# Gathers and scatters of two groups in one run: the last layer of a graph network on GpSimd

## The chip, the core and the metric

The kernel runs on one core of one Trainium2 chip. The metric is the device time of one execution in microseconds (us); lower is better. Three runs of the kernel before took 20184.65, 20187.51 and 20190.29 us, median 20187.51 us.

## The reference, cut to what matters

Four layers of message passing over the same graph: 12500 nodes of 32 floats, 400000 edges (src, dst), sorted by dst. After each layer the nodes are x = layernorm(x + layer(x)). Layers 0 to 2 each gather x[src] for every edge and sum messages into dst. The last layer, the one that is changed, sums messages in both directions:

```
def _mlp(h, W1, b1, W2, b2):
    return relu(relu(h @ W1 + b1) @ W2 + b2)
past, future = edge_index[0], edge_index[1]
x_past, x_future = x[past], x[future]
flow_fwd = _mlp(concatenate([x_future, x_past, edge_attr]), W1f, b1f, W2f, b2f)
fwd_agg = segment_sum(flow_fwd, future)
flow_bwd = _mlp(concatenate([x_past, x_future, edge_attr]), W1b, b1b, W2b, b2b)
bwd_agg = segment_sum(flow_bwd, past)
return _mlp(concatenate([fwd_agg, bwd_agg]), W1n, b1n, W2n, b2n)
```

fwd_agg is summed over dst, which is sorted, so a group of edges touches a window of 64 nodes. bwd_agg is summed over src, which is random.

## The kernel before, in words

The edges are cut into G = 625 groups of 640, each group in T = 5 parts of 128 edges. A group is a "turn" g. Every layer walks the groups in order, with a ring of RING = 4 slots; in the last layer turn g has slot (g + 3) mod 4, so that even turns have slots 3 and 1, odd turns slots 0 and 2.

In the last layer the random sum over src is held in two tables in DRAM, flows0 (slots 0 and 1) and flows1 (slots 2 and 3). A row of a table has the node's 32 values in the middle and ten accumulators of 32 floats around them: one accumulator for each slot and part, 20 in the two tables. For a turn, GpSimd issues

- five **gathers** (source, L627), one for each part: indirect DMAs that bring, for the part's 128 src nodes, the node's values and, in the same stretch of the row, the accumulator of this slot and part; 64 to 192 floats for each edge. `source_free` waits before them until the indices are loaded and the slot is free, and each gather waits until the scatter that last wrote the same accumulator has landed.
- five **scatters** (scatter, L644): indirect DMAs that write the accumulator back with this part's sums added. `ready` waits before them until DVE has made the indices (index_ready) and has added the sums to what was gathered (`add_held`, L1995, which counts slot_free up). After them GpSimd counts `retired` up.

Both kinds are issued by the same engine. The order of GpSimd's stream is written out by hand: `both(turn)` gathers turn g + 3 and then scatters turn g, so the stream alternates five gathers, five scatters. Three turns are gathered before the first call, and three turns are scattered alone after the last.

The other engines, turn by turn in the last layer:

- TensorE (PE), `body(turn)` at L1071: `pre(turn)` (L1015, first map), `srcT(turn + 1)` (L1001, five transposes of the NEXT turn's gathered rows, which wait for that turn's five gathers), then `second(turn)` (L1039 and L1041) and `combine(turn)` (L1049, sums over dst, and L1062, sums of equal src). All of it stands in one queue, in this order.
- ScalarE (ACT) copies the transposes out (L1368), applies the relus (L1374, L1381) and builds the matrices of equal src (L1389 to L1399) and equal dst (L1407, L1409).
- VectorE (DVE) after combine(turn): adds to the window of nodes (L1532), then `add_held(turn)` (L1995), then makes the next turn's scatter indices (L1974 to L1985). Before the last of these it waits for `retired`, that is, for the scatters of three turns earlier to be issued.
- SyncE (SP), `layer3(turn)`: waits for add_held of the turn four earlier (the slot's last user), then issues five loads from DRAM: the indices (L435), the dst row copied to 64 partitions (L471, 160 KB), the src row copied to 128 partitions (L472, 320 KB), the edge attributes (L473, 40 KB) and the window of projected nodes (L455, 32 KB). They are needed two turns later or more.

```
            def body(turn):
                pre(turn)
                srcT(turn.near(1))
                second(turn)
                combine(turn)
```

Of the kernel before, what the change touches and what calls it, by code (L numbers as in the profile page):

```python
# [30 lines left out]
RING = 4  # L31
# [34 lines left out]
def graph_kernel(nc, a, out):  # L66
    N = a["x"].shape[0]
    G = a["src"].shape[0] // E
# [13 lines left out]
    with ctx:  # L82
# [21 lines left out]
        def past(n):  # L104

            return n + 1
# [211 lines left out]
        def groups(eng, lo, hi, body):  # L318
            n = (hi - lo) // RING
            if n:  # L320
                with eng.Fori(0, n) as i:
                    for c in range(lo, lo + RING):
                        body(Turn(i, c, G))
            for g in range(lo + n * RING, hi):
                body(Turn(0, g, G))
# [26 lines left out]
        def standing(eng):  # L352


            eng.sem_inc(waits_passed, 1)

        def wait_used(eng, turn, layer):


            slot, lap, _ = turn.ring(layer)  # L360
            eng.wait_ge(slot_free[slot], past(lap + 1))
# [5 lines left out]
        def wait_tables(eng, stages):  # L367
            for n in (stages * K, stages * K + 1):
                eng.wait_ge(table_written[n % 2], past(written(n)))

        def source_part(slot, t):

            if slot % 2 == 0:
                return t * 32, XCOL + 32, t * 32
            return XCOL, XCOL + (t + 2) * 32, 0
# [6 lines left out]
        def held(slot):  # L382

            lo = xs3_at + slot * T * (T + 1) * 32 + (0 if slot % 2 == 0 else 32)
            return arena[:, lo:lo + T * (T + 2) * 32].rearrange("p (t f) -> p t f", t=T)[:, :, 0:32]
# [14 lines left out]
        def steps(wide):  # L400
            return G * NW if wide else G
# [198 lines left out]
        def gather(pool, layer):  # L600
            def body(turn, first=False):
                slot, lap, _ = turn.ring(layer)
                pool.wait_ge(idx_loaded[slot], lap * 16 + 16)
                if not first:
                    pool.wait_ge(slot_free[slot], past(lap))
                standing(pool)
                w = WIDTH[layer]
                for t in range(T):
                    pool.indirect_dma_start(xs[:, slot, t * w:(t + 1) * w], None, rows[layer][:, :],  # L609
                                            bass.IndirectOffsetOnAxis(ap=idx[:, slot, t:t + 1], axis=0))\  # L610
                        .then_inc(gathered[slot], 16)
            return body

        def pool_program(pool, wide):
            def order(slot):

                return range(T - 1, -1, -1) if slot % 2 == 0 else range(T)

            def source(turn, t, first):
                slot, _, _ = turn.ring(3)  # L620
                lo, hi, at = source_part(slot, t)
                at += t * (T + 1) * 32
                if not first:
                    uses = turn.ring(3)[2]
                    pool.wait_ge(scattered[slot][t], uses * 16)
                    standing(pool)
                pool.indirect_dma_start(xs3[:, slot, at:at + hi - lo], None, flows[slot // 2][:, :],  # L627
                                        bass.IndirectOffsetOnAxis(ap=idx[:, slot, t:t + 1], axis=0), element_offset=lo).then_inc(gathered[slot], 16)

            def source_free(turn):  # L630
                slot, lap, _ = turn.ring(3)
                pool.wait_ge(idx_loaded[slot], lap * 16 + 16)
                pool.wait_ge(slot_free[slot], past(lap))
                standing(pool)

            def ready(turn):
                pool.wait_ge(index_ready, turn.g + 1)
                wait_used(pool, turn, 3)
                standing(pool)

            def scatter(turn, t):
                slot = turn.ring(3)[0]
                lo = t * 32 if slot % 2 == 0 else XCOL + (t + 1) * 32
                pool.indirect_dma_start(flows[slot // 2][:, :],  # L644
                                        bass.IndirectOffsetOnAxis(ap=back_idx[:, slot, t:t + 1], axis=0),
                                        held(slot)[:, t, :], None, element_offset=lo).then_inc(scattered[slot][t], 16)

            groups(pool, RING, G, gather(pool, 0))
            def between(stage):

                pool.wait_ge(added[stage], past(steps(wide)))
                if stage == 1:
                    pool.memset(M, -BIG).then_inc(max_init, 1)
                    pool.drain()
                if stage == 2:
                    if wide:
                        pool.memset(stack[64:128, :, :], 0.0)
                    pool.memset(stack[32:64, :, :], 0.0).then_inc(stack_zero, 1)
                    pool.drain()
                for k, (lo, size) in enumerate(PIECES):  # L660
                    pool.wait_ge(y_mm, past(stage * K + k + 1))
                    pool.memset(S[0:64, lo:lo + size], 0.0).then_inc(cleared, 1)
                wait_tables(pool, stage + 1)

            between(0)
            groups(pool, 0, G, gather(pool, 1))
            between(1)
            groups(pool, 0, G, gather(pool, 2))
            between(2)
            pool.sem_inc(retired, RING - 2)  # L670
            lead = RING - 1
            for g in range(lead):
                source_free(Turn(0, g, G))
                for t in order(Turn(0, g, G).ring(3)[0]):
                    source(Turn(0, g, G), t, True)

            def both(turn, first=False):
                ahead = turn.near(lead)
                source_free(ahead)
                mine, theirs = order(turn.ring(3)[0]), order(ahead.ring(3)[0])  # L680
                for t in theirs:
                    source(ahead, t, first)
                ready(turn)
                for t in mine:
                    scatter(turn, t)
                pool.sem_inc(retired, 1)
            both(Turn(0, 0, G), True)
            groups(pool, 1, G - lead, both)
            for g in range(G - lead, G):
                ready(Turn(0, g, G))  # L690
                for t in order(Turn(0, g, G).ring(3)[0]):
                    scatter(Turn(0, g, G), t)

        @block.gpsimd
        def _(pool):
            pool.memset(S[:, :], 0.0).then_inc(zeroed, 1)
            pool.wait_ge(const_ready, 1)
            for g in range(RING):
                gather(pool, 0)(Turn(0, g, G), True)
            pool.wait_ge(flag_ready, 1)  # L700
            is_wide = pool.value_load(narrow_i[0:1, 0:1], min_val=0, max_val=1)
            with pool.If(is_wide == 0):
                pool_program(pool, False)
            with pool.Else():
                pool_program(pool, True)
# [1587 lines left out]
```

## Time and profile before

| what | number |
|---|---|
| median of three runs | 20187.51 us |
| the profiled execution's own time | 20191.05 us |
| its span, first to last instruction | 20189.2 us |
| PE busy | 16230.2 us (80%) |
| DVE busy | 9047.3 us (45%) |
| ACT busy | 8672.4 us (43%) |
| GpSimd (POOL) busy | 15004.7 us (74%), 15653 instructions |
| the last layer's loop, 12029 to 19966 us from the start | 7937 us, 625 groups, 6250 indirect DMAs |
| in it, PE busy | 6454.11 us |
| in it, POOL busy | 6027.78 us |
| last layer's closing part, 19966 to 20189 us | 223 us, no POOL instruction |

All times in rows are microseconds from the start of the span. A DMA instruction on POOL is busy while it is issued; when its data lands is seen in when an engine that waited for it starts. Waits, semaphore counts and register work are not counted as busy. Matmul ends are modelled.

### The profile page before, as it was taken

The page shows a single profiled execution, that of the slowest core. Times are in us where ns is not written, and L with a number is a line of the kernel's source. Part 1 is how long each engine was busy: PE and PEld are TensorE (multiplying, and loading weights), DVE is VectorE, ACT ScalarE, POOL GpSimd, SP SyncE. Part 2 cuts the span into 40 slices and gives each one's busy share as a digit, 9 for nine tenths or more (in the row PEclk, how much of TensorE's full clock was granted, in tenths as well). Part 3 has the DMA queues.
Part 4 walks back from the last instruction along what each step waited for, and adds up shares of the span by engine and source line. Part 5 has one row for each costly group of instructions (what it writes and reads, how often), then busy time and mean ns, then how long its engine had stood idle before and what let it go on. Part 6 is the DMA issues. An engine that isn't in the chain of part 4 may idle for free.

```text
span 20189.2 us, 333509 instructions
## 1 busy us (share of the span) xinstructions
PE 16230.2 (80%) x71472; PEld 12737.3 (63%) x71472; DVE 9047.3 (45%) x31626; ACT 8672.4 (43%) x22672; POOL 15004.7 (74%) x15653
## 2 busy tenths in 40 slices
PE   8889899888888887666666668888888888888885
PEld 6666666688888886555555555555555555555553
DVE  8999999822222223666666652222222222222223
ACT  5666666533333333222222224544444444544443
POOL 7777777777777777777777767777777777777774
PEclk6655555555555555565565555555555555555555
DMA  2222211111111112222222233333333333333334
GB/s 50 42 43 42 43 30 28 28 17 17 17 17 17 17 17 24 41 41 41 40 41 41 41 62 77 77 76 77 77 76 77 77 77 77 76 77 77 77 76 116
DMA packets 1789746, 1045.17 MB, mean 52 GB/s; under 512 B 1164662, under 2 KB 1569367, under 8 KB 1789415
## 3 DMA queue, kind: packets, MB, share of 16 engines
q0 software_dynamic: 520000, 415.40, 12.7%
q1 hardware_dynamic: 1238558, 592.62, 12.0%
q10 hardware_dynamic: 31142, 36.64, 0.5%
q8 instruction: 16, 0.26, 0.0%
q14 instruction: 30, 0.25, 0.0%
HBM read 940.58 MB, written 102.47 MB: 52 GB/s over the span
## 4 chain that ended last, share of the span: by engine, by line
POOL 26%; issue 24%; DMA 18%; DVE 14%; PE 11%; DVEq 5%; ACT 1%; POOLq 1%; SPq 0%; ACTq 0%
DMA xs<-rows,idx 11%; POOL arena L627 10%; POOL flows L644 9%; POOL xs L609 7%; DMA flows<-arena,back_idx 6%; PE ps L911 4%; PE ps L857 2%; DVE arena L1593 2%; DVE arena L1591 2%; PE ps L729 2%; DVE arena L1719 2%; DVE arena L1583 2%; DVEq L1526 2%; DVE arena L1581 1%; DVEq L1622 1%
## 5 line engine op out<-in xcount | busy, mean ns | idle before, releaser
L609 POOL DMA_INDIRECT xs<-rows,idx x6250 | 5949.2, 952 | 1941.2 <-issue 1795.9
L644 POOL DMA_INDIRECT flows<-arena,back_idx x3125 | 3029.8, 970 | 957.4 <-issue 881.3
L627 POOL DMA_INDIRECT arena<-flows,idx x3125 | 2998.0, 959 | 987.1 <-issue 947.1
L609 POOL DMA_INDIRECT xs<-in_x,idx x3125 | 2970.0, 950 | 971.1 <-issue 949.6
L1532 DVE TENSOR_TENSOR S<-ps,S 32x64 f32 (+1 forms) x1875 | 401.9, 214 | 6967.7 <-PE ps L1049 4532.2
L865 PEld LDWEIGHTS ps<-onehot,arena 128*128 128x128 f32 (+1 forms) x12500 | 2693.5, 327 | 0.2 <-issue 0.2
L865 PE MATMUL ps<-onehot,arena 128*128 128x64 f32 (+1 forms) x12500 | 2646.3, 409 | 0.0
L729 PE MATMUL ps<-w,arena 65*128 65x256 f32 x6250 | 2378.9, 563 | 161.4 <-ACT arena L1176 139.9
L729 PEld LDWEIGHTS ps<-w,arena 65*128 65x128 f32 x6250 | 1769.3, 289 | 623.4 <-issue 175.7
L911 PE MATMUL ps<-ident,xs 128*64 128x128 f32 x6250 | 1408.8, 407 | 679.3 <-DMA xs<-rows,idx 678.3
L1198 ACT ACTIVATE arena<-iota,rel 128x64 f32<-128x64 f32 x6250 | 1628.1, 335 | 220.7 <-issue 219.8
L911 PEld LDWEIGHTS ps<-ident,xs 128*64 128x64 f32 x6250 | 1164.1, 212 | 806.8 <-DMA xs<-rows,idx 582.2
L1041 PEld LDWEIGHTS ps<-w,arena 128*128 128x128 f32 x6250 | 1251.8, 301 | 486.9 <-issue 486.9
L1015 PE MATMUL ps<-arena,first 128*128 128x320 f32 x2500 | 1550.6, 776 | 1.4 <-ACT arena L1368 1.4
L1001 PE MATMUL ps<-ident,arena 128*32 128x128 f32 x3125 | 766.9, 410 | 910.9 <-DMA arena<-flows,idx 906.5
L1062 PE MATMUL ps<-msg,arena 128*128 128x32 f32 x6250 | 1464.5, 403 | 0.0
L1062 PEld LDWEIGHTS ps<-msg,arena 128*128 128x128 f32 x6250 | 1380.3, 329 | 105.4 <-issue 104.2
L1001 PEld LDWEIGHTS ps<-ident,arena 128*32 128x32 f32 x3125 | 373.3, 134 | 1570.0 <-DMA arena<-flows,idx 1429.5
L1041 PE MATMUL ps<-w,arena 128*128 128x64 f32 x6250 | 1362.8, 397 | 0.0
L1189 ACT ACTIVATE vs<-xs,sh 128x24 f32<-128x24 f32 x3125 | 748.4, 315 | 1196.8 <-DMA xs<-in_x,idx 901.7
L1049 PE MATMUL ps<-onehot,msg 128*32 128x64 f32 x6250 | 766.2, 308 | 568.2 <-ACT msg L1381 568.2
L1277 ACT ACTIVATE agg_sb<-ps 128x64 f32<-128x64 f32 x625 | 140.0, 224 | 2395.5 <-PE ps L865 2395.5
(195 smaller groups left out, 25264.5 us busy)
## 6 DMA issues: line engine op xcount, KB each, us to landing
dst_row<-in_dst_tp SPq DMA_DIRECT2D x1250, 160.0 KB
arena<-in_src_tp SPq DMA_DIRECT2D x625, 320.0 KB
xs<-rows,idx POOLq DMA_INDIRECT x6250
arena<-in_featT SPq DMA_DIRECT2D x625, 80.0 KB
xs<-in_x,idx POOLq DMA_INDIRECT x3125
arena<-flows,idx POOLq DMA_INDIRECT x3125
flows<-arena,back_idx POOLq DMA_INDIRECT x3125, 2.1
idx<-in_src SPq DMA_DIRECT2D x2500, 2.5 KB
```

Of the source, the lines that this page charges most:

```text
L609: pool.indirect_dma_start(xs[:, slot, t * w:(t + 1) * w], None, rows[layer][:, :], bass.IndirectOffsetOnAxis(ap=idx[:, slot, t:t + 1], axi ...
L627: pool.indirect_dma_start(xs3[:, slot, at:at + hi - lo], None, flows[slot // 2][:, :], bass.IndirectOffsetOnAxis(ap=idx[:, slot, t:t + 1], ...
L644: pool.indirect_dma_start(flows[slot // 2][:, :], bass.IndirectOffsetOnAxis(ap=back_idx[:, slot, t:t + 1], axis=0), held(slot)[:, t, :], N ...
L729: return pe.matmul(w_ps[slot % 2][t], hidT[0:65, slot, t * P:(t + 1) * P], w2[:, :], start=True, stop=True)
L865: last = pe.matmul(agg1_ps[k], prod[:, slot, t, lo:hi], onehot[:, oh, t, :], start=(t == 0), stop=(t == T - 1))
L911: last = pe.matmul(logit_ps[buf][0:W, t * P:(t + 1) * P], xs[:, slot, t * 35 + 33:t * 35 + 34].to_broadcast([P, W]), ident[:, :], start=Tr ...
L1001: last = pe.transpose(srcT_ps[0:32, t * P:(t + 1) * P], source_row(slot, t), ident[:, :])
L1015: pe.matmul(pre_ps[h], first3[:, slot, :], stack[:, slot, h * HALF:(h + 1) * HALF], start=True, stop=True).then_inc(pre_mm, 1)
L1041: last = pe.matmul(lin_ps[:, t * 64:(t + 1) * 64], hidden3[:, t * P:(t + 1) * P], w23[:, :], start=False, stop=(t == T - 1))
L1049: last = pe.matmul(fwd_ps, msg3[:, t, 0:32], onehot[:, 0, t, :], start=(t == 0), stop=(t == T - 1))
L1062: last = pe.matmul(comb_ps[:, t * 32:(t + 1) * 32], same[:, t, :], msg3[:, t, 32:64], start=True, stop=True)
L1198: act.activation(apart[:, t, :], iota[:, :], ACT.Square, bias=rel[:, bass.ds(turn.g * T + t, 1)], scale=-1.0)
```

## The change

The function `both` goes. In its place `four(turn)` gathers turns g + 2 and g + 3 and then scatters turns g and g + 1; it is called for every second turn. Two turns are gathered ahead of the first call where there were three. At the end one turn is left to gather and three to scatter. Every gather and every scatter of before is still issued, with the same waits; only their order in GpSimd's stream is another.

```
-            lead = RING - 1
-            for g in range(lead):
-                source_free(Turn(0, g, G))
...
-            def both(turn, first=False):
-                ahead = turn.near(lead)
-                source_free(ahead)
...
-                for t in theirs:
-                    source(ahead, t, first)
                 ready(turn)
-                for t in mine:
+                for t in order(turn.ring(3)[0]):
                     scatter(turn, t)
                 pool.sem_inc(retired, 1)
-            both(Turn(0, 0, G), True)
-            groups(pool, 1, G - lead, both)
...
+            def four(turn, first=False):
+                fetch(turn.near(2), first)
+                fetch(turn.near(3), first)
+                put_back(turn)
+                put_back(turn.near(1))
+
+            fetch(Turn(0, 0, G), True)
+            fetch(Turn(0, 1, G), True)
+            four(Turn(0, 0, G), True)
+            done = 2 + (G - 5) // RING * RING
+            with pool.Fori(0, (G - 5) // RING) as i:
+                for c in range(2, 2 + RING, 2):
+                    four(Turn(i, c, G))
+            for g in range(done + 2, G):
+                fetch(Turn(0, g, G))
+                put_back(Turn(0, g - 2, G))
+            for g in (G - 2, G - 1):
+                put_back(Turn(0, g, G))
```

`fetch` is source_free and the five gathers of a turn; `put_back` is ready, the five scatters and the count of retired.

**Inside the loop**, on GpSimd. In the names, idx_loaded1, slot_free1 and scattered1_0 are the semaphores of slot 1 (and part 0). Before:

```order
L637 REGISTER_ALU
L644 DMA flows<-arena,back_idx 12928x352 [waits index_ready,slot_free1]
L644 DMA flows<-arena,back_idx 12928x352 x4
L627 DMA arena<-flows,idx 128x64 [waits idx_loaded1,slot_free1,scattered1_0]
L627 DMA arena<-flows,idx 128x96 [waits scattered1_1]
L627 DMA arena<-flows,idx 128x128 [waits scattered1_2]
L627 DMA arena<-flows,idx 128x160 [waits scattered1_3]
L627 DMA arena<-flows,idx 128x192 [waits scattered1_4]
L637 REGISTER_ALU
L644 DMA flows<-arena,back_idx 12928x352 [waits index_ready,slot_free2]
L644 DMA flows<-arena,back_idx 12928x352 x4
```

With the change, on the same engine at the same slots:

```order
L627 DMA arena<-flows,idx 128x192 [waits scattered0_0]
L637 ISA
L644 DMA flows<-arena,back_idx 12928x352 [waits index_ready,slot_free1]
L644 DMA flows<-arena,back_idx 12928x352 x4
L637 REGISTER_ALU
L644 DMA flows<-arena,back_idx 12928x352 [waits index_ready,slot_free2]
L644 DMA flows<-arena,back_idx 12928x352 x4
L627 DMA arena<-flows,idx 128x64 [waits idx_loaded1,slot_free1,scattered1_0]
L627 DMA arena<-flows,idx 128x96 [waits scattered1_1]
L627 DMA arena<-flows,idx 128x128 [waits scattered1_2]
L627 DMA arena<-flows,idx 128x160 [waits scattered1_3]
L627 DMA arena<-flows,idx 128x192 [waits scattered1_4]
```

The scatters of slot 2, with their wait on slot_free2, moved ahead of the gathers into slot 1; the five gathers that stood between the two waits on slot_free stand there no longer.

**The end of the layer**, on GpSimd. Before:

```order
L627 DMA arena<-flows,idx 128x192 [waits scattered3_4]
L644 DMA flows<-arena,back_idx 12928x352 [waits index_ready,slot_free0]
L644 DMA flows<-arena,back_idx 12928x352 x4
L644 DMA flows<-arena,back_idx 12928x352 [waits index_ready,slot_free1]
L644 DMA flows<-arena,back_idx 12928x352 x4
L644 DMA flows<-arena,back_idx 12928x352 [waits index_ready,slot_free2]
L644 DMA flows<-arena,back_idx 12928x352 x4
L644 DMA flows<-arena,back_idx 12928x352 [waits index_ready,slot_free3]
L644 DMA flows<-arena,back_idx 12928x352 x4
```

With the change:

```order
L644 DMA flows<-arena,back_idx 12928x352 [waits slot_free0]
L644 DMA flows<-arena,back_idx 12928x352 x4
L693 REGISTER_ALU
L693 COMPARE_AND_BRANCH
L627 DMA arena<-flows,idx 128x64 [waits idx_loaded3,slot_free3,scattered3_0]
L627 DMA arena<-flows,idx 128x96 [waits scattered3_1]
L627 DMA arena<-flows,idx 128x128 [waits scattered3_2]
L627 DMA arena<-flows,idx 128x160 [waits scattered3_3]
L627 DMA arena<-flows,idx 128x192 [waits scattered3_4]
L644 DMA flows<-arena,back_idx 12928x352 [waits index_ready,slot_free1]
L644 DMA flows<-arena,back_idx 12928x352 x4
```

The last turn's gathers moved behind the scatters of slot 0; three turns of scatters follow them where there were four.

## Rows read from the trace of the kernel before

**Rows 1.** Busy time by stretch, 1000 us of the last layer: stretch, us, POOL busy, PEclk, DMA share, GB/s.
```profile
15200.00:16200.00 1000.00, 759.92 (x789) 0.52 0.31 77
```

**Rows 2.** Groups of instructions, 12200 to 19700 us: busy, mean ns, idle before, releaser.
```profile
L644 POOL DMA_INDIRECT flows<-arena,back_idx x2955 | 2865.1, 970 | 900.3 <-issue 828.7 <-DMA flows<-arena,back_idx 71.6
L627 POOL DMA_INDIRECT arena<-flows,idx x2955 | 2835.1, 959 | 900.2 <-issue 896.8 <-DMA flows<-arena,back_idx 3.4
```

**Rows 3.** Waits, 12200 to 19700 us: in total, times, longest.
```profile
PE ps L1001 <- DMA arena<-flows,idx: 853.2, 370, 5.1
POOL arena L627 <- issue: 896.8, 2944, 0.3
POOL flows L644 <- issue: 828.7, 2720, 0.3
```

**Rows 4.** Timeline of POOL, one run of gathers and one of scatters: start, duration, idle before.
```profile
15006.35 0.99 POOL L627 DMA_INDIRECT arena<-flows,idx  x1 [0.30 <-issue]
...
15008.91 0.95 POOL L627 DMA_INDIRECT arena<-flows,idx  x1 [0.30 <-issue]
...
15012.67 0.99 POOL L644 DMA_INDIRECT flows<-arena,back_idx  x1 [0.30 <-issue]
...
15015.25 0.96 POOL L644 DMA_INDIRECT flows<-arena,back_idx  x1 [0.30 <-issue]
...
15019.05 0.99 POOL L627 DMA_INDIRECT arena<-flows,idx  x1 [0.30 <-issue]
```

**Rows 5.** Timeline of the start of the last layer, POOL and DVE.
```profile
12035.26 0.95 POOL L627 DMA_INDIRECT arena<-flows,idx  x1 [0.30 <-issue]
...
12054.40 0.32 DVE L1995 TENSOR_TENSOR arena<-ps,arena 128x160 f32<-128x160 f32 x1 [2.04 <-PE ps L1062]
...
12055.59 0.99 POOL L644 DMA_INDIRECT flows<-arena,back_idx  x1 [1.87 <-issue]
```

**Rows 6.** Timeline of the end of the last layer's loop, POOL and DVE.
```profile
19943.40 0.96 POOL L644 DMA_INDIRECT flows<-arena,back_idx  x1 [0.30 <-issue]
...
19958.75 0.32 DVE L1995 TENSOR_TENSOR arena<-ps,arena 128x160 f32<-128x160 f32 x1 [2.04 <-PE ps L1062]
19959.87 0.96 POOL L644 DMA_INDIRECT flows<-arena,back_idx  x1 [4.13 <-issue]
```

**Rows 7.** Timeline of two turns' gathers, the transposes behind them, and the src load.
```profile
15010.96 0.54 SPq L472 DMA_DIRECT2D arena<-in_src_tp  x1
15011.42 0.95 POOL L627 DMA_INDIRECT arena<-flows,idx  x1 [0.31 <-issue]
...
15015.28 1.25 PE L1001 MATMUL ps<-ident,arena 128*32 128x128 f32 x5 [3.65 <-DMA arena<-flows,idx]
...
15024.12 0.95 POOL L627 DMA_INDIRECT arena<-flows,idx  x1 [0.30 <-issue]
...
15026.30 0.51 SPq L472 DMA_DIRECT2D arena<-in_src_tp  x1
...
15026.80 1.25 PE L1001 MATMUL ps<-ident,arena 128*32 128x128 f32 x5
...
15036.23 0.33 DVE L1995 TENSOR_TENSOR arena<-ps,arena 128x160 f32<-128x160 f32 x1 [2.04 <-PE ps L1062]
```

**Rows 8.** The same for the next turn, and for the one two turns on.
```profile
15036.81 0.95 POOL L627 DMA_INDIRECT arena<-flows,idx  x1 [0.30 <-issue]
15037.80 0.54 SPq L472 DMA_DIRECT2D arena<-in_src_tp  x1
...
15040.86 1.25 PE L1001 MATMUL ps<-ident,arena 128*32 128x128 f32 x5 [2.45 <-DMA arena<-flows,idx]
...
15061.92 0.54 SPq L472 DMA_DIRECT2D arena<-in_src_tp  x1
15062.20 0.95 POOL L627 DMA_INDIRECT arena<-flows,idx  x1 [0.30 <-issue]
...
15066.79 1.25 PE L1001 MATMUL ps<-ident,arena 128*32 128x128 f32 x5 [4.21 <-DMA arena<-flows,idx]
```

**Rows 9.** A turn with TensorE's clock raised in it: stretch, us, PE busy, PEclk, DMA share, GB/s.
```profile
15003.15:15004.48 1.33, 1.33 (x11) 1.00 0.86 159
```

**Rows 10.** Timeline of that turn, its transposes and its add_held.
```profile
15001.56 0.93 PE L1001 MATMUL ps<-ident,arena 128*32 128x128 f32 x5
...
15009.45 0.33 DVE L1995 TENSOR_TENSOR arena<-ps,arena 128x160 f32<-128x160 f32 x1 [2.04 <-PE ps L1062]
```

More of the change, by code:

```diff
@@ L670, in pool_program, with fetch, put_back @@
             pool.sem_inc(retired, RING - 2)
-            lead = RING - 1
-            for g in range(lead):
-                source_free(Turn(0, g, G))
-                for t in order(Turn(0, g, G).ring(3)[0]):
-                    source(Turn(0, g, G), t, True)
-            def both(turn, first=False):
-                ahead = turn.near(lead)
-                source_free(ahead)
-                mine, theirs = order(turn.ring(3)[0]), order(ahead.ring(3)[0])
-                for t in theirs:
-                    source(ahead, t, first)
+            def fetch(turn, first=False):
+                source_free(turn)
+                for t in order(turn.ring(3)[0]):
+                    source(turn, t, first)
+            def put_back(turn):
                 ready(turn)
-                for t in mine:
+                for t in order(turn.ring(3)[0]):
                     scatter(turn, t)
                 pool.sem_inc(retired, 1)
-            both(Turn(0, 0, G), True)
-            groups(pool, 1, G - lead, both)
[L689 to L692, printed above, removed]
+            def four(turn, first=False):
[15 more added lines that the diff above has]
+                put_back(Turn(0, g, G))
         @block.gpsimd
```

## The prediction

> **What bounds the kernel now.** I first read who waits in the last layer. The stretch and group views show GpSimd (POOL) busy for 759.92 of 1000 us [rows 1], and the rest of its time is short gaps: before 2955 scatters 900.3 us, before 2955 gathers 900.2 us, all put down to "issue" or to a DMA that cost nothing more [rows 2]. The list of waits says that the longest such gap is 0.3 us [rows 3]. So POOL never waits: the layer is 6250 issues end to end, and PE is the one that waits, 853.2 us, for gathers to land [rows 3]. The timeline gives POOL's beat [rows 4]: from 15006.35 to 12.67 a run of five gathers, 6.32 us; from there to 19.05 five scatters, 6.38 us. A turn takes 12.70 us, two turns 25.40.
>
> I then read the dependence that the order of POOL's stream has to cover. Let e be the end of a turn's fifth gather on POOL.
> - Landing: for e = 15025.07 PE's transposes of that turn start at 15026.80, 1.73 us later, and the 320 KB src load was issued 1.23 us after e. For e = 15012.37 they start 2.91 us after, with the load 1.41 us before e [rows 7]. For e = 15037.76 they start 3.10 us after, load at +0.04; for e = 15063.15 it is 3.64 us, load 1.23 us before e [rows 8].
> - PE's queue: the transposes of turn n+1 stand ahead of second(n) and combine(n). So add_held(n) needs the gathers of turn n+1. From the transposes of n+1 to the end of add_held(n) it is 15036.56 - 15026.80 = 9.76 us; from the transposes of n to the end of add_held(n), with no wait between, 15036.56 - 15015.28 = 21.28 us [rows 7].
> - Reaction: twice POOL did wait for add_held, at the layer's two ends. Its scatter starts 12055.59 - 12054.72 = 0.87 us after the end of DVE's instruction [rows 5] and 19959.87 - 19959.07 = 0.80 us after it [rows 6]. I take 0.83.
>
> **The switch from gathers to scatters: a gain.** The first instruction of a run takes 0.99 us where 0.95 or 0.96 is usual. Three steady gathers take 15012.67 - 15008.91 = 3.76 us, 1.253 each; three steady scatters 3.80, 1.267 each [rows 4]. Five would be 6.26 and 6.33; the runs take 6.32 and 6.38. A switch costs 0.055 us to gathers and 0.047 to scatters. Where two turns of one kind already follow each other, the first of the second turn is 0.95 [rows 5] or 0.96 [rows 6]: no price at a join. Two turns go from four switches to two: 25.40 - 0.10 = 25.30 us if nothing waits. Over 311 calls of `four` that is 31 us gained.
>
> **The dependence, turn by turn.** All terms from the rows above.
> - Even turn g: after e(g) come now one run of gathers, two of scatters, two of gathers, then its scatters: 0.30 + 6.26 + 12.71 + 12.58 = 31.85 us. Needed: landing 3.0 + 21.28 + 0.83 = 25.1. Covered, 6.7 us to spare.
> - Odd turn g+1: its add_held needs the gathers of g+2. In the order before, from e(g+2) to the scatters of g+1 there were five runs, 0.30 + 6.38 + 6.32 + 6.38 + 6.32 = 25.7 us. Now there are two, the gathers of g+3 and the scatters of g: 0.30 + 6.26 + 6.38 = 12.94 us. Needed: landing + 9.76 + 0.83 = landing + 10.59. The limit is a landing of 2.35 us. **The undisturbed 1.73 would pass, the disturbed 2.91 to 3.64 do not.** This wait takes the place of the switch saved.
> - Which landing? SP issues the src load 15037.80 - 15036.56 = 1.24 us after the end of add_held [rows 7, 8], here that of turn g. If POOL waits for the odd turn, a pair lasts landing + 10.59 (e to scatters of g+1) + 6.33 + 6.32 - 0.30 (these scatters and the gathers of g+4, to the next e), in all landing + 22.94. The load comes at landing + 21.28 + 1.24 after e(g), that is 22.52 - 22.94 = 0.4 us before e(g+2), whatever the landing. That lies between the loads at -1.41 (2.91) and +0.04 (3.10), so I take their mean, 3.0. An undisturbed landing can't last: with 1.73 the load comes at 24.25 in a pair of 25.30, 1.05 us before e, near the 3.64 of [rows 8].
> - So a pair is 3.0 + 22.94 = 25.94 us against 25.40, 0.54 more; times 311: 168 us. Bounds for the landing: 1.73 (below the limit, so -31 us) and 3.64 (26.58, +367 us).
>
> The Trainium skill (DMA: Bandwidth & Descriptors, "Anatomy of one DMA") gives a DMA issued by GpSimd some 2.0 us plus its bytes at 436 GB/s, which is 2.2 us for this gather of 98 KB, whoever else transfers; that would pass under the limit and take the wait away. The landings of 2.91 to 3.64 us here speak against it, and the measured ones decide.
>
> **Edges.** At the start turn 1's scatters follow turn 0's at once. PE needs 21.28 - 9.76 = 11.5 us for a turn that waits for nothing. So from the first scatter of turn 0, 0.87 us after add_held(0), POOL has 6.33 us of work and then idles about 11.5 - 6.33 = 5.2 us, where before it issued gathers. At the end one run of scatters less follows the last gathers, so these come 6.3 us later; the last scatters wait for PE's chain from there, as they do before (idle 4.13 [rows 6]). Together +12 us.
>
> **Everything else in the queues.** The index load of the next user of a slot is issued after add_held; in the new order its gathers start at least two runs later (12.7 us), before at least one. A gather waits for the scatter that wrote its accumulator: ten places behind it now, five before. DVE's last index step waits for the scatters of three turns earlier, which are issued earlier or at the same place in relation to add_held. Cost nothing, all three; were one uncovered, it would show as a wait of L627 on POOL. Behind POOL's wait stand the scatters of g+1 and both runs of gathers, so PE's next transposes slip with it: that is why the whole 0.64 us over 25.30 counts.
>
> **Sum.** Own time of the profiled execution 20191.05 + 168 + 12 = 20371; the median of the runs lies 3.5 us lower: **20367 us, 0.9% slower**. About 0.2% (40 us) is what a measurement of this kernel can tell from no change.
>
> **Rivals.**
> - *Not slower: the odd turns' wait doesn't arise* (15%). It decides at a landing of 2.35 us, and at TensorE's clock. In the stretch at 15003 the granted clock was 1.00 (2.4 GHz; 0.52 is the mean, so mostly 1.2 GHz) where the transposes before it had waited for nothing, and the same path took 15009.78 - 15001.56 = 8.22 us in place of 9.76 [rows 1, 9, 10]. With it 3.0 + 8.22 + 0.83 = 12.05 fits into 12.94. If that, or a quick landing, holds in nearly all pairs: -31 + 12 = -20 us, 20168. Against it: by the forecast the odd turn's path begins with transposes that PE waited for, and the raised clock of the rows stands behind some that waited for nothing. If it held in one pair of five it would take 0.64 x 62 = 40 us off the forecast. The rule of the Trainium skill quoted above would end here too.
> - *Slower by more* (10%): the load at -0.4 us hits worse than the mean of its neighbours; the trace has no gather with the load just there. At 3.64 in all pairs: 20187.5 + 367 + 12 = 20566.
> - *The reaction is shorter where the wait is short* (5%, "same"). Both values of 0.83 come from waits of over 1.8 us. If only the usual gap of 0.30 is needed, a pair is 25.41 and the time 20187.5 + 3 + 12 = 20203.
> - That the change doesn't do what it says is excluded by the rows of the order.
>
> **How the numbers follow.** The forecast with landings between some 2.6 and 3.4 us (+60 to +300 us) has 67%, its own range 20240 to 20490. Faster by over 0.2% would need more than the switches hold (31 us): 3%, for what I don't see. Within 0.2%: the first and third rival, 20%. Slower by over 0.2%: 77%. To leave out no more than 2 in 10 the range reaches down to the first rival, 20165, and up to 20500.
>
> **What would show it.** In the profile of the changed kernel POOL's L644 should have, once in two turns, an idle of about 0.9 us (0.64 over the 0.30) released by DVE L1995 or "issue"; L627 should show none. The mean of L644 and L627 should fall (970 and 959 ns now) by some 5 ns each as switches halve. Turns should land in pairs 6.3 us apart, PE wait for the even ones and for no other. I am wrong if L644's gaps stay at 0.30: then the pair lasts 25.30. I am wrong in the place if L627 waits, and in the mechanism if the src load is issued elsewhere than about 0.4 us before the end of the even turn's fifth gather.

## The result, and the profile after

The changed kernel takes 20322.68 us (median of 4 runs, 20312.0 to 20341.4) against 20188.9 us before (4 runs): ratio 1.0067, 95% interval 1.0054 to 1.0081. It is slower by 134 us; forecast were 180 us, in a range of 20165 to 20500. The profiled execution took 20312.0 us, its span is 20310.1 us, 120.9 us more than before. It is the fastest of the four, 11 us under their median, so the profile accounts for 121 of the 134 us.

First the groups of POOL and the one line where TensorE waits for gathers, 12200 to 19700 us, the same stretch as in [rows 2, 3]; L644 is the scatters, L627 the gathers, L1009 the transposes (L1001 before; below the edit all lines moved by 8). The last number before the releasers is the idle time ahead of the group's instructions.

```profile
L644 POOL DMA_INDIRECT flows<-arena,back_idx x2910 | 2807.3, 965 | 1028.5 <-issue 944.6 <-DVE arena L2003 83.9
L627 POOL DMA_INDIRECT arena<-flows,idx x2915 | 2777.1, 953 | 888.5 <-issue 882.4 <-DVE back_idx L1993 4.9 <-DVE arena L2003 1.2
...
L1009 PE MATMUL ps<-ident,arena 128*32 128x128 f32 x2915 | 715.0, 409 | 1013.1 <-DMA arena<-flows,idx 1013.1
```

And from the list of waits of the same stretch (total, times, longest):

```profile
PE ps L1009 <- DMA arena<-flows,idx: 1013.1, 292, 4.5
POOL flows L644 <- issue: 944.6, 2833, 2.1
POOL arena L627 <- issue: 882.4, 2895, 0.3
...
POOL flows L644 <- DVE arena L2003: 83.9, 77, 1.8
```

Two things moved, as the two terms of the forecast have it. Both kinds of issue are shorter: 965 and 953 ns, before 970 and 959 [rows 2]. And the scatters, which never waited longer than 0.3 us [rows 3], now do, up to 2.1 us; the gathers still don't. In one stretch of 7500 us 2910 scatters are issued, before 2955. TensorE waits for gathers 292 times, once in two turns, where before it was 370 times.

The timeline shows one pair. It is the view of [rows 4, 7], with the rows that matter here: the src load on SP, the end of the even turn's gathers, the transposes, add_held of the odd turn, its first scatter.

```profile
15005.80 0.94 POOL L627 DMA_INDIRECT arena<-flows,idx  x1 [0.30 <-issue]
15006.25 0.53 SPq L472 DMA_DIRECT2D arena<-in_src_tp  x1
15007.05 0.95 POOL L627 DMA_INDIRECT arena<-flows,idx  x1 [0.30 <-issue]
...
15009.99 1.25 PE L1009 MATMUL ps<-ident,arena 128*32 128x128 f32 x5 [3.08 <-DMA arena<-flows,idx]
...
15019.33 0.32 DVE L2003 TENSOR_TENSOR arena<-ps,arena 128x160 f32<-128x160 f32 x1 [2.04 <-PE ps L1070]
15020.46 0.96 POOL L644 DMA_INDIRECT flows<-arena,back_idx  x1 [1.08 <-issue]
```

The fifth gather ends at e = 15006.74, the load was issued 0.49 us before, the transposes start 3.25 us after e. From there to the end of add_held (15019.65) it is 9.66 us, and the scatter starts 0.81 us later, after a gap of 1.08 us. The first gather of the odd turn (15007.05) takes 0.95 and the first scatter of the odd turn 0.96 us: a join has no price.

I read the whole loop of the layer in the POOL timeline, gap by gap:

| from the first gather to the end of the last scatter | before | changed |
|---|---|---|
| length | 7936.9 us | 8064.2 us |
| gaps on POOL over 0.34 us | 2 | 262, all before scatters |
| what gaps over 0.34 have above the usual 0.30 | 5.4 us | 169.4 us |
| what is left | 7931.5 us | 7894.8 us |

So the waits cost 164.0 us and the switches saved gave back 36.7 us: +127.3 us. Of the 6.4 us by which the span grew less than that, 5.4 us lie ahead of the loop (its first gather starts at 12023.55 where it was 12028.99) and 1 us behind it. Of the waits, 15.6 us are at the two ends of the loop and 154 us at 258 of the scatter runs in between, 0.49 us for each of the 311 pairs.

### The profile page after: what moved, and what is told of

It is laid out like the page before. It is cut to its first block, busy times and chain, and to the rows that moved or that the text cites. A ratio compares the mean times of both kernels' runs of the same rounds, so it can differ in the third digit from the quotient of the medians.

```text
span 20310.1 us, 333667 instructions
## 1 busy us (share of the span) xinstructions
PE 16162.2 (80%) x71472; PEld 12741.8 (63%) x71472; DVE 9050.7 (45%) x31626; ACT 8671.9 (43%) x22672; POOL 14963.8 (74%) x15653
## 4 chain that ended last, share of the span: by engine, by line
PE 35%; DMA 18%; issue 14%; DVE 14%; POOL 10%; DVEq 5%; ACT 2%; ACTq 2%; SPq 0%; POOLq 0%
DMA xs<-rows,idx 11%; POOL xs L609 8%; PE ps L1070 6%; DMA arena<-flows,idx 6%; PE ps L1049 5%; PE ps L919 4%; PE ps L1057 4%; PE ps L1009 3%; PE ps L1023 3%; PE ps L1047 3%; DVE arena L1601 2%; PE ps L865 2%; PE ps L737 2%; DVE arena L1599 2%; POOL arena L627 2%
## 5 line engine op out<-in xcount | busy, mean ns | idle before, releaser
L644 POOL DMA_INDIRECT flows<-arena,back_idx x3125 | 3014.7, 965 | 1120.3 <-issue 1029.8
L627 POOL DMA_INDIRECT arena<-flows,idx x3125 | 2977.1, 953 | 989.2 <-issue 945.8
L1009 PE MATMUL ps<-ident,arena 128*32 128x128 f32 x3125 | 766.6, 409 | 1093.0 <-DMA arena<-flows,idx 1093.0
L1009 PEld LDWEIGHTS ps<-ident,arena 128*32 128x32 f32 x3125 | 411.1, 140 | 1681.6 <-DMA arena<-flows,idx 1384.3
```

Of the source, the lines that this page charges most:

```text
L644: pool.indirect_dma_start(flows[slot // 2][:, :], bass.IndirectOffsetOnAxis(ap=back_idx[:, slot, t:t + 1], axis=0), held(slot)[:, t, :], N ...
L1009: last = pe.transpose(srcT_ps[0:32, t * P:(t + 1) * P], source_row(slot, t), ident[:, :])
```

## The experiments

They ran in two sets on two chips, numbers 3 and 9. The kernel before takes 20144.11 us in the first set (e3, e4, e7) and 20144.76 us in the second (r1, e5, e6, e8), some 44 us less than in the result above, whose chip is not on record. Each run is read against the kernel before of its own set; where two runs of different sets are compared, the 0.7 us between their bases stands in the difference. "Landing", "path" and "reaction" are the prediction's three terms, and e is, as there, the end of the even turn's fifth gather.

**The changed kernel again, as their base (r1).**

> The changed kernel once more, on the chip of these runs, as the base for its variants. Theory and rivals alike: about 0.67% above the kernel before. The step in that number that is not yet apart is the raised clock: if the src load of an even turn comes later where TensorE's clock stayed low and earlier where it rose, the same two clusters (about -0.5 and -1.8 us) show again.

Measured: 20276.6 us (4 runs), ratio 1.0067, interval 1.0051 to 1.0082, 132 us slower. The src loads do fall into two clusters. Of the 292 pairs from 12200 to 19700 us, 151 have the load issued on average 0.48 us before e, with landings of 3.11 us on average and gaps before the odd turn's scatters of 0.98; 141 have it 1.91 us before e, with landings of 2.70 and gaps of 0.59.

**The src load later (e3).** SyncE holds the src load, and the two behind it, until the gathers of turn n-2 have landed; the edit is in `layer3`, on top of the changed kernel. The first four turns are written out, without the wait.

```
                 sp.dma_start(dst_row[64:128, slot, :], ...)
+                if later:
+                    near_slot, near_lap, _ = turn.near(-2).ring(3)
+                    sp.wait_ge(gathered[near_slot], near_lap * (16 * T) + 16 * T)
                 sp.dma_start(src_row[:, slot, :], ...)
```

> As e1, but the load of the dst row (160 KB) is issued where it was and only the load of the src row (320 KB) and those behind it wait for the gathers of turn n-2. If the src load is what stretches the landing: as e1, about 20170 us. If the dst load does a part of it in proportion to its bytes (a third of 1.25 us): landing about 2.2 us, still under the limit of 2.4, time about 20170 to 20190. If the dst load does most of it: waits as before, over 20270. Rivals A and B as in e1: 20310 to 20340.

The e1 it speaks of would have held back the dst load as well; it was not run, and 20170 us is on the scale of the first chip, 19 us under the kernel before. Rival A is that a run of ten is slower in itself, rival B that the landing is a fixed cost of a gather, whatever else transfers. Measured: 20123.02 us (10 runs), ratio 0.9989, interval 0.9980 to 0.9999: 21 us under the kernel before, 154 us under the changed one. The groups of POOL in the same stretch, and the rows of a pair from its timeline:

```profile
L649 POOL DMA_INDIRECT flows<-arena,back_idx x2973 | 2859.7, 962 | 906.4 <-issue 877.5 <-DVE arena L2008 28.3 <-DMA flows<-arena,back_idx 0.6
L632 POOL DMA_INDIRECT arena<-flows,idx x2975 | 2827.4, 950 | 906.7 <-issue 877.4 <-DVE arena L2008 26.2 <-DVE back_idx L1998 3.0
```

```profile
15451.58 0.95 POOL L632 DMA_INDIRECT arena<-flows,idx  x1 [0.30 <-issue]
...
15454.13 0.34 SPq L475 DMA_DIRECT2D arena<-in_src_tp  x1
...
15454.16 1.25 PE L1014 MATMUL ps<-ident,arena 128*32 128x128 f32 x5 [3.65 <-DMA arena<-flows,idx]
...
15463.50 0.33 DVE L2008 TENSOR_TENSOR arena<-ps,arena 128x160 f32<-128x160 f32 x1 [2.03 <-PE ps L1075]
...
15465.42 0.95 POOL L649 DMA_INDIRECT flows<-arena,back_idx  x1 [0.30 <-issue]
```

The landing is 1.63 us (15454.16 - 15452.53), over 296 pairs of the same stretch 1.87 on average and at most 2.26, under the limit of 2.35; one more pair has 2.64, and its scatters are the only ones there that wait (gap 0.49). The path stays 9.67 us. The gap before the odd turn's scatters is 0.30: no wait, and the gaps of the scatters come to 906.4 us, 0.305 each. Nothing in the runs of ten was changed, so they cost nothing by themselves (rival A falls). The landing hangs on what SyncE loads beside it (rival B falls).

Which load it is, the trace shows in part. Where the dst load is issued 2.4 us or more before e, the landing is 1.73 us on average (181 pairs), and with the src load 1.96 us before e, behind a dst load at 2.54, it is 2.63 us in the changed kernel (135 pairs). These 0.9 us belong to the src load and the two small ones behind it, which the edit moves together and no run takes apart. The dst load does a part too: where it is issued only 1.75 us before e, e3 has 2.10 us (116 pairs), 0.37 us more and still under the limit. What it does at 1.1 us before e, its place in the near cluster, no run shows by itself.

**The transposes later (e4).** The edit in `body` of TensorE; ScalarE's body has srcT and targets behind relu_out to match.

```
                 pre(turn)
-                srcT(turn.near(1))
                 second(turn)
+                srcT(turn.near(1))
                 combine(turn)
```

> The changed kernel, but TensorE does the transposes of turn n+1 behind second(n) and ahead of combine(n), and ScalarE follows that order. The loads stay where they are. Theory: from the transposes of n+1 to add_held(n) only combine is left, about 5.3 us in place of 9.67; needed 3.0 + 5.3 + 0.8 = 9.1 us of 12.94 even with a disturbed landing; no wait on POOL, about 20170 us. Rival A (runs of ten are slower in themselves): 20310 to 20340. Another way to fail: TensorE or ScalarE takes over 12.65 us a turn in the new order, then TensorE stops waiting for gathers and the time is above 20190.

Measured: 20116.73 us (10 runs), ratio 0.9986, interval 0.9976 to 0.9996, 27 us under the kernel before and 160 under the changed one. The loads stay where they were in the code. From its timeline:

```profile
15453.01 1.25 PE L1009 MATMUL ps<-ident,arena 128*32 128x128 f32 x5 [2.65 <-DMA arena<-flows,idx]
...
15457.85 0.33 DVE L2003 TENSOR_TENSOR arena<-ps,arena 128x160 f32<-128x160 f32 x1 [2.03 <-PE ps L1070]
...
15464.10 0.96 POOL L644 DMA_INDIRECT flows<-arena,back_idx  x1 [0.30 <-DMA flows<-arena,back_idx]
```

The path is 5.17 us, and add_held ends 5.9 us before the scatters that need it start. The landing fell too, to 1.73 us on average over 297 pairs: add_held of the even turn is also earlier, so the load is issued about 6 us before e, and the trace shows no transfer of SyncE's queue starting from 1.5 us before e until the landing. So e4 removes the wait in two ways at once, by the shorter path and by the quicker landing; each alone would be enough by the sum.

**The same order on the kernel before (e5).** The control for the last run.

> The kernel before with e4's order on TensorE and ScalarE. Theory (POOL never waits in the kernel before, so the path to add_held is worth nothing there): the same time as before within 0.05%, but for the drain at the end, up to 4 us. Rival (e4 gained by TensorE's order and not by the runs of ten on top of it): 0.14% under the kernel before, as e4.

Measured: 20139.43 us (10 runs), ratio 0.9998, interval 0.9989 to 1.0007, 5.3 us under. POOL's groups show the usual gap and nothing else, so a shorter path is worth nothing in the order before; the 5.3 us fit what the kernel before waits at the loop's two ends (5.4 us in its profile; here no gap is over 0.34). What e4 gains below this, 23 us, is the gain of the runs of ten less their ends.

```profile
L644 POOL DMA_INDIRECT flows<-arena,back_idx x2963 | 2862.8, 966 | 902.9 <-issue 902.6 <-DMA flows<-arena,back_idx 0.3
L627 POOL DMA_INDIRECT arena<-flows,idx x2962 | 2832.8, 956 | 902.3 <-issue 891.7 <-DVE back_idx L1985 10.7
```

**A longer path (e7 and e8).** One more copy on VectorE, in `add_held`, on the changed kernel and on the kernel before. Its output is not used.

```
                 v.wait_ge(comb_mm, past(turn.g + 1))
+                v.tensor_copy(denom[:, :], ratio[:, :])
                 v.tensor_tensor(held(slot), comb_ps, held(slot), ALU.add)...
```

> The changed kernel with one more copy on VectorE (128x512, output not used) between the wait for combine and add_held. Its duration d should be 0.3 to 0.65 us. Theory: every pair of turns has POOL waiting already, so each pair gets longer by d: 311 x d, 95 to 200 us above the changed kernel, and the gap before an odd turn's scatters grows by d. Rival A: the path has spare time and nothing changes, 20310 to 20340.

> The kernel before with e7's copy on VectorE. Theory: 12 us of spare stand between add_held and the scatters in this order, so a copy of 0.44 us changes nothing: within 0.05% of before. Rival (the copy costs time by loading VectorE or the memory it shares, not by lengthening the path): as in e7, about 1% slower than its base.

Measured: on the changed kernel 20490.01 us (2 runs), 213 us over its base. The ratio to the kernel before is 1.0172, interval 1.0152 to 1.0193. On the kernel before 20153.04 us (8 runs), ratio 1.0005, interval 0.9995 to 1.0015, 8 us over its base. The same copy costs 213 us where the path has no time to spare and next to nothing where it has 12 us. The 213 us are a little over the 95 to 200 expected. From the timeline of the first:

```profile
15456.77 0.94 POOL L627 DMA_INDIRECT arena<-flows,idx  x1 [0.30 <-issue]
15457.88 0.43 DVE L2003 COPY denom<-ratio 128x512 f32<-128x512 f32 x1 [2.04 <-PE ps L1070]
15458.02 1.11 POOL L627 DMA_INDIRECT arena<-flows,idx  x1 [0.30 <-issue]
...
15464.10 1.25 PE L1009 MATMUL ps<-ident,arena 128*32 128x128 f32 x5 [4.04 <-DMA arena<-flows,idx]
...
15473.44 0.43 DVE L2003 COPY denom<-ratio 128x512 f32<-128x512 f32 x1 [2.03 <-PE ps L1070]
15473.79 0.32 DVE L2004 TENSOR_TENSOR arena<-ps,arena 128x160 f32<-128x160 f32 x1
...
15474.91 0.96 POOL L644 DMA_INDIRECT flows<-arena,back_idx  x1 [1.94 <-DVE arena L2004]
```

The path grew from 9.66 to 10.01 us on average (add_held starts 0.35 us after the copy does), times 311: 109 us. A second part is on POOL itself: the issue above takes 1.11 us in place of 0.94; 217 issues in the loop take over 1.0 us, 31 us above 0.95 in all. Of these, 207 start 0.05 to 0.25 us after the copy does; the issues that start later in the copy stay under 1.0 us. The rest, some 70 us, goes with longer landings (3.15 us on average over 284 pairs, 2.91 in r1). Why they are longer was not tried. In e8 48 issues take over 1.0 us, 6.8 us above 0.95 in all, and that is nearly all of its 8 us: they are the price of the issues, not of the path.

**The ends of the loop (e6).** e4 with the order of before at both ends; between them 308 calls of `four`.

```
+            for g in range(4):
+                fetch(Turn(0, g, G), True)
+            put_back(Turn(0, 0, G))
+            for g in (4, 5):
+                fetch(Turn(0, g, G))
+                put_back(Turn(0, g - 3, G))
+            put_back(Turn(0, 3, G))
...
+            fetch(Turn(0, G - 3, G))
+            fetch(Turn(0, G - 2, G))
+            put_back(Turn(0, G - 5, G))
+            fetch(Turn(0, G - 1, G))
+            for g in range(G - 4, G):
+                put_back(Turn(0, g, G))
```

> e4 with the order of before at the layer's two ends: four turns gathered and the first turns alternated before the runs of ten begin, and the last turn gathered ahead of the scatters of the fourth turn from the end. Theory: the switch gain stays (-31 us) and the 12 us of the edges go: about 12 us under e4, 0.20% under the kernel before. If the edges cost nothing: the same as e4, 0.14% under.

Measured: 20112.28 us (11 runs), ratio 0.9984, interval 0.9975 to 0.9993: 32 us under the kernel before, the lowest median of all, and 4.5 us under e4 rather than 12. The intervals of e4 and e6 overlap, so the step between them is read from the profiles. There the loop is 7882.9 us long against 7889.6 in e4, so 6.7 us; gaps over 0.34 us have 2.9 us above the usual 0.30, in e4 9.8. The forecast of 12 was for the long path; with the short one the ends wait less already. Without those gaps the loop is 7880 us in e4, e6 and e3, 7878.2 in r1, and 7911.6 in the control e5 (which has none): the runs of ten are worth 31 to 33 us here.

## Why the prediction was right, and where its sizes were off

- **What bounds the kernel.** POOL's issues, end to end, before; that stands. A path shortened in the order before gained 5 us (e5), as much as is waited at the loop's ends, and one lengthened lost 8 (e8), nearly all of it in longer issues.
- **The switch.** Forecast 0.10 us a pair, 31 us. Measured 37 us in the first pair of profiles, 31 to 33 in the experiments. The join without a price was right: 0.95 and 0.96 us.
- **The dependence of the odd turn.** Right in place (scatters, once in two turns, gathers never), in kind and nearly in its limit. In the changed kernel, 12200 to 19700 us, every pair with a landing up to 2.49 us passes without a wait and every one from 2.50 us on waits; the forecast limit was 2.35, with the longer path and reaction. With landings of 1.87 us on average (e3) the whole loss went. The prediction counts "five runs" between e and the odd turn's scatters in the order before; there are four, and its sum of 25.7 us has four. The three terms: reaction 0.83 forecast, 0.80 to 0.81 in each of the 258 waited pairs here and the 277 of r1; path 9.76 forecast, 9.66 to 9.67 measured in all 292 pairs of the stretch; landing 3.0 forecast, 2.93 on average over them.
- **The load's place.** Forecast 0.4 us before e; 157 of these 292 pairs have it at 0.51. The other 135 have it at 1.96 on average, and there the landing is 2.63 and not 3.19 us. This is the term that was mis-sized, together with the path: I took one place for all pairs. The prediction names a load elsewhere than about 0.4 us before e as a sign that its mechanism is wrong, and in nearly half of the pairs that sign is there: the chain from add_held to the load to the landing holds in them, but its first part is 1.4 us shorter. That the mean landing still came close to 3.0 is luck: the near pairs have more, the others less. In the sum a wait of 0.64 us a pair became 0.49: 0.12 less for the shorter path and reaction, 0.07 less for the landing, and some 0.03 more because the 50 pairs that don't wait give no spare time back.
- **The ends.** Forecast 12 us; measured 15.6 - 5.4 = 10 us.
- **The rivals.** "The wait doesn't arise" holds for some pairs, and was made for all by moving the src load. The raised clock that it counted on did come, but in the even turn's path, where it doesn't shorten the odd turn's path (9.66 to 9.67 us in all 292 pairs, granted clock 0.50). It works by another way, through the place of the load, as shown below. "The load hits worse" came in small: 3.19 us at the near place where 3.0 was taken; over 3.6 us are only 21 of the 292. The short reaction fell: it is 0.81 us also where the gap is only 0.35 us.
- The Trainium skill (DMA: Bandwidth & Descriptors, "Anatomy of one DMA") gives 2.2 us for this gather, an estimate from its fixed part and its rate, with no term for other traffic. Measured from the end of the issue the landing is 1.73 us where no load of SyncE is in flight beside it (e4) and 3.19 where the src load is issued 0.51 us before e, so here other traffic has a part, of up to 1.5 us. The same page's section "Issuing engines are not separate DMA queues" has DMAs of all engines interleave on the same 16 DMA engines; that the src load on SyncE's queue stretches a gather on GpSimd's agrees with it.

What moves the load is seen beside TensorE's granted clock. Each row is a stretch, its length, TensorE's busy time and matmuls, the granted clock, the DMA share and GB/s, in the changed kernel:

```profile
15012.00:15019.00 7.00, 6.23 (x32) 0.50 0.14 35
...
15022.80:15024.20 1.40, 1.40 (x11) 1.00 0.84 208
...
15035.60:15044.60 9.00, 8.23 (x37) 0.50 0.16 38
```

The first and the last are paths of odd turns, behind transposes that TensorE waited for: 0.50, which is 1.2 GHz. The one between is in the even turn's path, behind transposes that waited for no gather (the first row below has no idle): 1.00, 2.4 GHz. That path took 15029.94 - 15009.99 = 19.95 us where [rows 7] have 21.28, and these rows show what follows: the next load comes 1.61 us before e (15032.79) and the landing is 2.80 us.

```profile
15021.31 1.27 PE L1009 MATMUL ps<-ident,arena 128*32 128x128 f32 x5
...
15029.62 0.32 DVE L2003 TENSOR_TENSOR arena<-ps,arena 128x160 f32<-128x160 f32 x1 [2.04 <-PE ps L1070]
...
15031.18 0.53 SPq L472 DMA_DIRECT2D arena<-in_src_tp  x1
15031.84 0.95 POOL L627 DMA_INDIRECT arena<-flows,idx  x1 [0.30 <-issue]
...
15035.59 1.25 PE L1009 MATMUL ps<-ident,arena 128*32 128x128 f32 x5 [3.79 <-DMA arena<-flows,idx]
```

It is so without exception in the 292 pairs from 12200 to 19700 us:

| even turn's path | clock raised in it | clock low |
|---|---|---|
| turns | 134 | 158 |
| granted clock, odd turn's transposes to add_held | 0.70 to 0.72 | 0.50 |
| the whole path | 19.24 to 19.95 us | 21.09 to 21.10 us |
| next src load before e | 1.61 to 2.38 us | 0.44 to 0.80 us |
| landing there, mean | 2.64 us | 3.18 us |
| odd turn's scatters that don't wait | 49 | 0 |

r1 splits in the same way, 142 and 150. (The turn just ahead of the stretch makes up the 135th early load and the 50th pair without a wait.) So in these pairs the wait is gone behind a raised clock that never touched the odd turn's path. That the clock is the cause rests on this split; no run changed it by itself. Why it rises in some turns stays open: the odd turn's transposes waited for no gather in any of the 292.

## What to carry to other kernels

An engine that never waits can still be one reordering away from waiting: before you lengthen the runs in its stream, count for every wait what will stand between the event that starts the path and the instruction that needs its end, here 12.94 us where there were 25.7, and set it against the path measured in the trace. A path on another engine may hang on a later transfer than its name says (add_held of one turn on the gathers of the next); moving one step in that engine's order can give back more than the run length gains. And where a landing is part of the path, look which large load is issued beside it: the load itself may be free to go elsewhere. A place that is read from one or two turns can be one of two clusters; count it over the loop before it goes into a sum.

## What the runs showed of the hardware that I had not expected

- A gather's landing in relation to the issue of a 320 KB load on another queue: 3.19 us with the load 0.51 us before the end of the gather's issue, 2.63 with 1.96 before, 1.73 with 6 before. With the load held back until the gathers have landed it is 1.73 where the 160 KB load was issued 2.4 us or more before, and 2.10 where it was 1.75 before.
- An indirect DMA's issue on GpSimd takes 1.00 to 1.19 us in place of 0.94 when it starts 0.05 to 0.25 us after a copy of 128x512 floats from SBUF to SBUF on VectorE (214 issues in e7); those that start later in the copy stay under 1.0. The copy is lengthened in turn, from 0.43 us to 0.57 on average and 0.68 at most, when it starts 0.5 to 0.7 us after an issue did (310 copies in e8). The Trainium skill (SBUF — State Buffer, "SBUF: two separate sides") says that such a copy locks GpSimd out of the port it writes descriptors through; the lengthened issue agrees.
- From the end of DVE's add_held to the start of a waiting indirect DMA on GpSimd it is 0.80 to 0.81 us in 535 pairs of two profiles, down to a gap of 0.35 us.
